# The scaling product of the gated part, from VectorE to GpSimd

**Trace summary.** How to read it: one execution, slowest core, us unless ns; L and a number is a source line. 1 busy time by engine, 2 the same in 40 slices (tenths; PEclk the granted TensorE clock), 3 DMA queues, 4 the chain that set the end, 5 groups by cost and what they waited for, 6 DMA issues and landing times.

```text
span 743.7 us, 13368 instructions; the slowest of 8 cores (738.0 to 743.7 us)
## 1 busy us (share of the span) xinstructions
PE 710.0 (95%) x4182; PEld 403.4 (54%) x4182; DVE 555.0 (75%) x1356; ACT 372.9 (50%) x783; POOL 297.7 (40%) x347
## 2 busy tenths in 40 slices
PE   8899999999999999999899999999999999999997
PEld 4454555554445445453677887787553333354554
DVE  2366689999999998830389999997679999832543
ACT  3423434623555656687144446555265217697711
POOL 5221036714776876978433444544220000002120
PEclk9999999999999999999999999999999999999999
DMA  8551061030000000000130000000100000000000
GB/s 235 128 128 23 18 186 34 17 87 16 1 1 2 16 2 2 16 2 15 27 56 4 1 1 1 1 1 1 30 1 1 2 16 1 1 18 23 2 28 8
DMA packets 22302, 21.50 MB, mean 29 GB/s; under 512 B 8634, under 2 KB 16828, under 8 KB 22204
## 3 DMA queue, kind: packets, MB, share of 16 engines
q1 hardware_dynamic: 20988, 18.28, 9.9%
q0 software_dynamic: 768, 1.57, 0.9%
q10 hardware_dynamic: 480, 0.79, 0.5%
HBM read 11.29 MB, written 0.62 MB: 16 GB/s over the span
## 4 chain that ended last, share of the span: by engine, by line
PE 26%; DVE 12%; issue 7%; ACT 3%; POOL 2%; POOLq 0%; ACTq 0%; DVEq 0%
PE rotary_ps_out L1732 4%; PE rotary_ps_slot L1771 3%; PE rotary_ps_scores L1714 3%; PE rotary_ps_slot L1688 3%; PE rotary_ps_scores L1771 3%; PE rotary_ps_slot L1788 3%; DVE rotary_ps_slot L2067 2%; DVE rotary_piece_max L2065 2%; ACT rotary_probs L1822 2%; DVE rotary_h_work L2134 1%; PE rotary_ps_scores L1788 1%; PE rotary_ps_slot L1751 1%; DVE rotary_h_source L2153 1%; PE rotary_ps_slot L1780 1%; PE rotary_ps_slot L1747 1%
## 5 line engine op out<-in xcount | busy, mean ns | idle before, releaser
L1210 ACT ACTIVATE latent_probs<-latent_ps_scores 128x512 f32<-128x512 f32 (+1 forms) x320 | 148.6, 540 | 121.0 <-PE latent_ps_scores L1070 70.7
L1295 POOL TENSOR_TENSOR latent_both<-latent_probs 128x512 f32<-128x512 f32 (+2 forms) x144 | 157.9, 1117 | 65.4 <-ACT latent_probs L1210 64.6
L1355 DVE TENSOR_REDUCE latent_piece_max<-latent_ps_slot 128x1 f32<-128x512 f32 x192 | 119.5, 680 | 9.1 <-PE latent_ps_slot L1024 8.8
L1024 PE MATMUL latent_ps_slot<-latent_k_stack,latent_q_stack 96*128 96x512 f32 (+3 forms) x320 | 117.2, 414 | 2.6 <-issue 1.0
L1070 PE MATMUL latent_ps_scores<-latent_q_stack,latent_k_stack 98*128 98x512 f32 (+1 forms) x320 | 109.2, 397 | 1.1 <-ACT latent_probs L1210 0.8
L1822 ACT ACTIVATE rotary_probs<-rotary_ps_scores 128x512 f32<-128x512 f32 (+3 forms) x160 | 72.1, 550 | 51.2 <-PE rotary_ps_scores L1714 41.2
L1024 PEld LDWEIGHTS latent_ps_slot<-latent_k_stack,latent_q_stack 96*128 96x128 f32 x320 | 56.2, 189 | 49.3 <-DVE latent_piece_max L1355 20.5
L1070 PEld LDWEIGHTS latent_ps_scores<-latent_q_stack,latent_k_stack 98*128 98x128 f32 x320 | 59.6, 191 | 30.5 <-ACT latent_probs L1210 17.7
L1359 DVE CUSTOM_DVE_ANT_0 latent_ps_slot<-latent_ps_slot,future_q 128x128 f32<-128x128 f32 (+3 forms) x128 | 59.5, 514 | 18.7 <-PE latent_ps_slot L1024 18.6
L1094 PE MATMUL latent_ps_out<-latent_probs,latent_v_tiles 128*32 128x512 f32 (+3 forms) x640 | 66.7, 534 | 0.6 <-ACT latent_probs L1210 0.6
L2005 POOL TENSOR_TENSOR rotary_quantized<-rotary_h_work,rotary_h_scale 128x704 f32<-128x704 f32 x20 | 29.0, 1450 | 87.9 <-DVE rotary_h_work L2134 82.1
(11 more groups left out here) (254 smaller groups left out, 1206.7 us busy)
## 6 DMA issues: line engine op xcount, KB each, us to landing
latent_q_stack<-w_gate_up_T_high SPq DMA_DIRECT2D x28, 128.0 KB, 2.4
x_tok<-in_x SPq DMA_DIRECT2D x4, 512.0 KB, 10.5
latent_q_stack<-w_gate_up_T_low SPq DMA_DIRECT2D x14, 128.0 KB, 2.4
latent_inverse_all<-latent_inverse SPq DMA_DIRECT2D x28, 64.0 KB, 2.0
latent_k_stack<-latent_k_part POOLq DMA_DIRECT2D x24, 64.0 KB, 2.0
raw_gu<-in_w_gu SPq DMA_DIRECT2D x1, 1408.0 KB, 8.8
latent_probs<-in_wqT_a SPq DMA_DIRECT2D x1, 1024.0 KB, 9.9
latent_probs<-in_wo_a SPq DMA_DIRECT2D x1, 1024.0 KB, 10.5
```

What stands on the lines that cost most here:

```text
L1024: nc.tensor.matmul(out[:, 0:w], stacks.q[0:MROW, u % att.ring, row * P:(row + 1) * P], stacks.k[0:MROW, g % att.kv_groups, c * CH:c * CH + ...
L1210: nc.scalar.activation(probs[:, s % att.probs_slots, bank, off:], ps_s[number % SCORE_BANKS][:, off:], ACT.Exp, scale=att.scale).then_inc( ...
L1295: nc.gpsimd.tensor_tensor(both[:, a % SUM_BUFFERS, bank, off:], probs[:, 2 * pair % att.probs_slots, bank, off:], probs[:, (2 * pair + 1) ...
L1355: nc.vector.reduce_max(piece_max[:, u, row, c:c + 1], scored, AX_X).then_inc(slot_read, 1)
```

**Starting point.**

| what | value |
|---|---|
| time, median of 3 runs | 744.56 us |
| profiled execution: its time, its span | 745.5 us, 743.7 us |
| TensorE busy | 710.0 us (95%) |
| VectorE busy | 555.0 us (75%) |
| ScalarE busy | 372.9 us (50%) |
| GpSimd busy | 297.7 us (40%) |

**Reference program.**

```python
def fp4_quant_dequant(x):
    xb = x.reshape(shape[:-1] + (shape[-1] // BLOCK, BLOCK))      # BLOCK = 16
    scale = jnp.max(jnp.abs(xb), axis=-1, keepdims=True) / 6.0
    scale = jnp.maximum(scale, jnp.float32(1e-12))
    xn = xb / scale
    idx = jnp.searchsorted(_MID, jnp.abs(xn))
    q = _GRID[idx] * jnp.sign(xn) * scale
    return q.reshape(shape)

def _L0_ffn_ref(x, w_gate, w_up, w_down):                          # H, I = 256, 704
    gate = fp4_linear(x, w_gate)
    y = fp4_linear(x, w_up)
    h = jax.nn.silu(gate) * y
    return fp4_linear(h, w_down)

x = x + attention_a(layernorm(x))
x = x + _L0_ffn_ref(layernorm(x), w_gate, w_up, w_down)
x = x + attention_b(layernorm(x))
x = x + _L0_ffn_ref(layernorm(x), w_gate, w_up, w_down)
```

**Modification.** Step 3 of the h part's quantization, the product of the gated values (128x704) with the reciprocal of their block scale, is issued by GpSimd in place of VectorE; in the plan it has 1,400 ns there, where it had 810 on VectorE. The formula, the buffers and the semaphore that counts the steps stay as they are. As the plan orders all the work of this phase, the order of other instructions can be another one too.

```diff
@@ tile() @@
     for k in range(8):
-        job("ACT" if k == 5 else "DVE", ("quant_h", t, k), (810, 100, 350, 810, 440, 650, 810, 810)[k], ...
+        job(("DVE", "DVE", "DVE", "POOL", "DVE", "ACT", "DVE", "DVE")[k], ("quant_h", t, k), (810, 100, 350, 1400, 440, 650, 810, 810)[k], ...
@@ GpSimd @@
+                    elif op[0] == "quant_h" and op[2] == 3:
+                        t = op[1]
+                        pool.wait_ge(h_step, 8 * t + 3)
+                        nc.gpsimd.tensor_tensor(by_block(h_work[:]), by_block(h_source[:]), spread_blocks(h_inverse[:]), ALU.mult).then_inc(h_step, 1)
@@ VectorE @@
-                    elif op[0] == "quant_h" and op[2] != 5:
+                    elif op[0] == "quant_h" and op[2] not in (3, 5):
```

More of the change, by code:

```diff
@@ L600, in tile @@
     for k in range(8):
-        job("ACT" if k == 5 else "DVE", ("quant_h", t, k), (810, 100, 350, 810, 440, 650, 810, 810)[k], [("quant_h", t, k - 1) if k else ("from", "products", t, 2)] +
+        job(("DVE", "DVE", "DVE", "POOL", "DVE", "ACT", "DVE", "DVE")[k], ("quant_h", t, k), (810, 100, 350, 1400, 440, 650, 810, 810)[k], [("quant_h", t, k - 1) if k else ("from", "products", t, 2)] +
             (earlier("scale_h") if k == 1 else []), port=k > 2 and k != 5)
```

**Forecast.** VectorE and TensorE were taken as both full in the feed-forward stage, so freed VectorE time gains at most about 4 us; the chain's period stays. 744.6 + 3.1 (2.4 for sixteen tiles, 0.75 last) gave about 747.5 us, range 742 to 756.

**Effect.** New time over old: 1.0104, so slower.

| | before | with the change |
|---|---|---|
| time, undisturbed runs | 743.99 to 749.22 us | 751.70 to 754.77 us |
| ratio to before | 1 | 1.0104 (95% interval 1.0069 to 1.0139) |
| profile: span of the slowest core, spans of all cores | 743.7, 738.0 to 743.7 us | 752.7, 740.9 to 752.7 us |
| feed-forward stage, per core | 144.5 to 147.7 us | 150.2 to 150.5 us |
| from there to the last addition, per core | 209.8 to 212.2 us | 208.7 to 217.4 us |

The median of all ten runs, 760.72 us, holds five in which the cores of one die were slowed down; the ratio leaves such runs out. The change is slower by 1.0%, about 8 us. The stage is counted on VectorE from the start of the first block maximum of the gated part to the start of the last addition of a down projection into the batch's tokens.

A forecast was written before the change was run, and what follows sets the result against it.

The forecast's parts named there:

- the 3.1 us of the whole forecast: Feed-forward stages: loss added to 744.6 us, from 0.15 us per tile over sixteen tiles and 0.75 us for the last.
- The term for the sixteen tiles: Feed-forward stage before the second attention: neighbouring VectorE work landing in front of a link, 0.15 us per tile, 2.4 us.
- The chain: Gated part to last rounding, tile after tile: grows 0.61 us plus 0.15 us to 7.87 us, the period of now (7.89).
- the two crossings between engines: In each tile's chain: two more handovers between engines because GpSimd does the product, estimated at 0.15 us.
- The last tile: Chain of the final tile, 7.11 us before: nothing hides its growth, put at 0.75 us.
- The named danger: Sixteen tiles: neighbour's VectorE work doesn't fit the gap, about 0.95 us each, ending at 760 us; slower chance 0.09.
- the 17.1 us of idle time: GpSimd before its 1501 ns row in the feed-forward stage: idle 17.1 us, so it has room for the product.

**Why the prediction was too low.**

**The main cause of the measured outcome.** The change is about 1% slower (1.0104 in ten runs, 1.0132 on the chip of the experiments) because TensorE's clock falls to half at the start of the second attention, 8 to 11 us behind the last work on the feed-forward block. With eleven filler matmuls put into the 2.3 us in which TensorE stands idle there, and nothing else edited, the changed kernel ran at 1.0017 (1.0000 to 1.0033) of the kernel before: 8.6 us of the 9.8 us lost there came back. On the slowest core 7.3 us of this are that fall of the clock; some 1.7 us more are a second, shorter fall in the last tile. The way to the long fall has four steps. Moving the product made the program's list scheduler sort all engines' work anew. In the new order 12 score pieces of the second attention (matmuls whose results VectorE reads) stand ahead of the last down projection, where none stood. So they are missing when GpSimd first waits for the copy of the core's own rows by DMA (4.4 us from its issue), adds to them, and only then makes the layernorm value that VectorE needs next. VectorE then stands 2.12 us in front of the instruction that reads this value, TensorE's output buffers are full, and it idles 2.34 us. Behind that the granted clock is 0.50 for 17 to 20 us on five of eight cores, and the time is that of the slowest core.

**The step that failed: the sum ended where the feed-forward block ends.** The prediction took 2.4 us for sixteen tiles and 0.75 us for the last one, 747.5 us in all, and let the rest of the program stand as it was. It had no term for TensorE's clock and none for the new order. The new order could be seen coming: the order of all work comes out of a plan in which the moved product has another engine and another time, and the program sets its fillers by that plan. The missing term measured 8.6 us, nearly three times the 3.1 us of the whole forecast. The term for the sixteen tiles was too small as well: on the core that was slowest before and with the change the stage grew by 4.3 us (146.04 to 150.36), where 2.4 had been put. That core's span grew by 9.0 us, 4.3 in this stage and 4.7 behind it.

**The chain: right in kind, its size missed.** The prediction said that the product lies in a chain that runs from tile to tile, and that the chain's growth eats what VectorE is relieved of. VectorE did fall from 24.93 to 22.61 busy us of 25 while the period of neighbouring tiles grew. The prediction compared its chain of 7.87 us with a period of 7.89 us; that was one of the shortest of fifteen periods (7.9 to 9.6 us), and their mean rose from 8.62 to 9.04 us, by 0.42 us where 0.15 had been put. The product itself was put at 1.50 us and takes 1.43, and the two crossings between engines, put at 0.15 us, cost about 0.05 in the last tile. The rest is waiting: in most of the first twelve tiles the product starts 0.1 to 0.7 us after the reciprocal that it needs, as GpSimd is still at rows of the x part, and in some tiles VectorE has other work in front of the next link (1.1 to 2.1 us in three of them). Fifteen periods grew by some 6.3 us and the work behind the last of them shrank by 2.0, which makes the 4.3 us of the stage.

These 4.3 us still flatter the change: before, the clock fell for some 3 us within the stage on seven of eight cores, with the change on none. The one core that kept it whole took 144.5 us, 5.7 us less than the 150.2 us with the change.

About 2 us came back behind the stage: 207.9 us to the end with the clock kept whole, against 209.8 before. That they are the score pieces done early, which need not be done late, is argued and not tested. With the fillers the change costs 0.0017 x 745 = 1.3 us (0 to 2.5); the kernel before has short falls of the clock of its own in this comparison.

**The chain and the order can't be added up.** With the product on GpSimd but the old order the stage took 154.6 to 157.8 us; with the new order but the product on VectorE 152.7 to 155.9 us; with both 150.2 to 150.5 us, and before, with neither, 144.5 to 147.7 us. Each order is made for its engine. The engine alone costs some 8 to 12 us, falls of the clock within the stage included, and the new order gives about half of that back or more, by laying other VectorE work beside GpSimd's product, but empties the place where the clock then falls.

**The last tile: right.** Its chain grew from 7.11 to 7.67 us, 0.56 us where 0.75 had been put. Nothing hides it, as said.

**The named danger came in part.** The way to a slower end had been that the neighbour's VectorE work doesn't fit into the gap, because GpSimd's product meets it on the memory or GpSimd is at its other rows, at 0.95 us in each of sixteen tiles. Both showed, smaller. GpSimd's other rows held the product up by 0.1 to 0.7 us, as said; the 17.1 us of idle time that the prediction read as room were those of five tiles together. And in nine of sixteen tiles a VectorE instruction of the neighbouring x part was held beside GpSimd's product, though no semaphore stood between the two: the product of the x part, for one, took 0.88 us and more where it takes 0.42, and all nine together took 4.0 us more than alone. Most of this lies in time in which VectorE would have waited anyway: in eight of these nine tiles the next link starts 0.07 to 0.20 us after GpSimd's product has ended, where 0.03 us is the least. The larger loss came from another engine, further on.

What stays open: why the same idle time of 2.3 us is followed by 3 us of half clock on one core and 17 to 20 us on another, and why the clock falls again in the last tile of those cores. That the pieces done early are what opens the idle time is read from the trace; they weren't put back alone, and the fillers weren't tried in the kernel before, whose clock was whole at that place on seven of eight cores and fell briefly elsewhere.

**What to carry to other kernels.**

Where a program orders its own work by a plan, an edit to one entry of the plan is an edit to the whole order: compare the order of every engine, not only the time of the moved instruction, and look for stretches behind the stage where TensorE has lost the work that kept it busy. Read the granted clock per core and per few microseconds; a mean of 0.98 on the slowest core beside 0.995 on the fastest went with a difference of 12 us between them. A product moved off a full engine gained nothing here, as it is a link of the chain that sets the period: the stage grew by 4 us in an order that lays other VectorE work into just that time, and by 8 to 12 us in one that doesn't. To see whom the moved instruction slows, compare the instructions that run beside it, and not those of its own chain, which never do.

**What the runs showed of the hardware.**

An idle time of 2.34 us, in a stretch in which TensorE was otherwise busy with short pieces, was followed by a granted clock of 0.50 for two windows of 6 us in which TensorE was busy 6.00 of 6.00 us: being busy did not bring the clock back at once, and the matmuls that went through fell to about half (20 and 23 against 41 and 41). With the idle time filled the clock stayed at 1.00. The Trainium skill, "TensorE: Matmul & The Clock Gate", section "Part 1: The HAM clock gate", says that the array runs at 1.2 or 2.4 GHz by how busy it has been of late, with 1.2 GHz as the state of rest; the rows agree in the two levels, 0.50 and 1.00.

GpSimd's product of 128x704 with a reciprocal spread over blocks took 1430 ns against VectorE's 892, a factor of 1.6. The Trainium skill, "GPSIMD Engine Reference", section "Elementwise — side-by-side cycle accounting", has 1.96 for an addition of fp32 tensors; the measurement here is milder.

Beside GpSimd's product VectorE's product of the x part (128x256) took 0.88 us in three tiles and 1.12 in a fourth where it takes 0.42, and in each of the four it ended 0.28 us after GpSimd's product. Eight instructions beside it that read a PSUM buffer (those that write `rotary_x_low`) kept their 0.42 us.
